# Five store buffers in the scans, a later and thinner load of lines, and a reordered first pyramid

**Trace summary.** One profiled execution on the slowest core, in us unless ns is written; L12 is line 12 of the kernel. 1 busy time (PEld: TensorE's weight loads), 2 busy tenths in 40 slices (PEclk: granted clock), 3 DMA queues, 4 the chain that ended last, 5 costly groups with the idle time before them and its releaser, 6 DMA issues.

```text
span 651.8 us, 18908 instructions; the slowest of 8 cores (640.8 to 651.8 us)
## 1 busy us (share of the span) xinstructions
PE 559.1 (86%) x7498; PEld 295.9 (45%) x7498; DVE 559.2 (86%) x1089; ACT 416.5 (64%) x795; POOL 290.4 (45%) x409
## 2 busy tenths in 40 slices
PE   1799988779977777999999989697899898988894
PEld 0277755544443555545454544353433333433342
DVE  3689995766787458999999999599999999999992
ACT  0477853544665356555555555253798989888896
POOL 0001012000002002544444444243799999999997
PEclk9799997999997999999999999799899999999998
DMA  8999961119923391566666665743355555655563
GB/s 235 261 296 281 330 241 66 69 41 310 331 77 85 83 194 44 154 167 160 174 160 184 171 167 152 193 119 106 112 182 179 179 183 175 187 173 185 173 191 116
DMA packets 97560, 112.19 MB, mean 172 GB/s; under 512 B 8896, under 2 KB 76224, under 8 KB 97344
## 3 DMA queue, kind: packets, MB, share of 16 engines
q1 hardware_dynamic: 97472, 110.99, 59.1%
HBM read 71.50 MB, written 38.54 MB: 169 GB/s over the span
## 4 chain that ended last, share of the span: by engine, by line
PE 26%; ACT 17%; issue 6%; SPq 6%; DMA 3%; DVE 2%; POOL 0%; ACTq 0%; POOLq 0%; DVEq 0%
PE ps L1825 16%; ACT modes L1889 7%; ACT s_cu L1875 6%; PE ps L1811 4%; PE ps L1817 3%; SPq L1627 3%; ACT tab L1889 2%; PE ps L1791 2%; SPq L205 2%; PE ps L1799 2%; DMA s_part<-modes 1%; SPq L1625 1%; DVE s_ncx L1713 1%; ACT modes L1887 1%; DMA s_part<-tab 1%
## 5 line engine op out<-in xcount | busy, mean ns | idle before, releaser
L1759 POOL TENSOR_TENSOR s_u<-low,images 128x256 f32<-128x256 f32 x224 | 163.6, 730 | 102.5 <-DVE low L1701 97.0
L1713 DVE TENSOR_TENSOR_SCAN s_ncx<-ps,images 128x512 f32<-128x512 f32 x112 | 135.8, 1213 | 0.1
L1723 DVE TENSOR_TENSOR_SCAN s_dx<-ps,s_ncx 128x255 f32<-128x255 f32 x192 | 120.7, 668 | 0.1
L1701 DVE SCALAR_TENSOR_TENSOR low<-s_u,ps 128x256 f32<-128x256 f32 x253 | 99.6, 394 | 12.7 <-PE ps L1791 8.6
L1875 ACT ACTIVATE s_cu<-s_u 128x512 f32<-128x512 f32 x127 | 80.1, 631 | 37.2 <-POOL s_u L1759 35.5
L1825 PE MATMUL ps<-s_cu,conv_w 64*64 64x256 f32 x1024 | 83.7, 397 | 19.1 <-ACT s_cu L1875 19.1
L1825 PE MATMUL ps<-s_ncx,conv_w 64*64 64x256 f32 x1024 | 79.8, 382 | 8.6 <-ACT tab L1885 4.3
L1765 POOL TENSOR_TENSOR modes<-modes,images 128x256 f32<-128x256 f32 x84 | 61.5, 732 | 3.7 <-ACT modes L1901 1.5
L1825 PE MATMUL ps<-s_dx,conv_w 64*64 64x256 f32 x768 | 59.7, 381 | 0.0
L1825 PEld LDWEIGHTS ps<-s_cu,conv_w 64*64 64x64 f32 x1024 | 30.2, 133 | 62.2 <-ACT s_cu L1875 57.7
L1885 ACT COPY modes<-ps 128x512 f32<-128x512 f32 x48 | 28.2, 587 | 38.2 <-PE ps L1825 20.4
(11 more groups left out here) (250 smaller groups left out, 1058.2 us busy)
## 6 DMA issues: line engine op xcount, KB each, us to landing
images<-in_x SPq DMA_DIRECT2D x16, 1024.0 KB, 14.1
images<-s_part SPq DMA_DIRECT2D x61, 256.0 KB, 2.9
out<-modes SPq DMA_DIRECT2D x48, 256.0 KB, 2.1
images<-in_L_real SPq DMA_DIRECT2D x16, 512.0 KB, 12.4
images<-in_L_imag SPq DMA_DIRECT2D x16, 512.0 KB, 15.7
images<-in_x SPq DMA_DIRECT2D x28, 256.0 KB, 4.3
s_part<-modes SPq DMA_DIRECT2D x46, 128.0 KB, 3.2
s_part<-modes SPq DMA_DIRECT2D x92, 64.0 KB, 3.0
```

The source lines that it names most:

```text
L1701: op = nc.vector.scalar_tensor_tensor(carry[at % 2][:, :], prev, 0.0, g, ALU.max, ALU.mult)
L1713: nc.vector.tensor_tensor_scan(line(m, ncx[i][:].rearrange("p r w -> p (r w)")), line(m, pg.ps[:, H_GATES[m % 2]]), line(m, xs[tile_of(m)] ...
L1723: op = nc.vector.tensor_tensor_scan(line(m, dx[i][:, r, 1:W]), line(m, pg.ps[:, H_GATES[m % 2], r * W:(r + 1) * W][:, body]), line(m, ncx[ ...
L1759: op = nc.gpsimd.tensor_tensor(u[i][:, r, :], carry[at % 2][:, :], x, ALU.subtract)
```

**Old kernel.**

| what | value |
|---|---|
| time, median of 3 (lowest, highest) | 651.3 us (649.78, 656.81) |
| the profiled execution's own time | 653.8 us |
| its span, slowest core (all cores) | 651.8 us (640.8 to 651.8) |
| busy, share of the span: TensorE, VectorE, ScalarE, GpSimd | 86%, 86%, 64%, 45% |
| DMA from issue to landing: 256 KB from in_x, 128 KB from in_x, 128 KB from s_corner | 4.3, 3.9, 2.9 us |
| granted TensorE clock, mean of core 0 | 0.971 |

**Task.**

```python
def reference(x, coefficients, projections, L3_conv_weights, L3_conv_conv_w, L3_conv_conv_b):
    x = x + spectral(_gn(x), L0)      # rfft2, mix 32x32 modes over the channels, irfft2
    x = x + _wavelet_pyramid(_gn(x))  # 3 levels: blur by [.25,.5,.25], every second row and column
    x = x + spectral(_gn(x), L2)
    x = x + scans(_gn(x))
    return x

def _dir_scan(xT, w_seq):             # out[i] = relu(w[i-1] * out[i-1] + x[i])
    ...

def scans(inp):
    w_up, w_down, w_left, w_right = jax.nn.sigmoid(weights)
    uc, dc = ...                      # _dir_scan down the rows, and up
    lc, rc = ...                      # _dir_scan along each row, both ways
    ctx = jnp.concatenate([lc, rc, uc, dc], axis=1)
    out = jnp.einsum('bkhw,ck->bchw', ctx, conv_w) + conv_b[None, :, None, None]
    return jnp.maximum(out, 0.0)
```

**Modification.**

- The scans' tiles leave by five buffers `z` in place of four; the fifth lies in the first stage's tables from column "D1" on.
- Four groups of lines are loaded ahead of the scans in place of three. In the scans half a group is loaded at the steps with m % 5 equal to 0 or 2, in place of every second step.
- The sums of the last two tiles (mean added, `x` subtracted) are one VectorE operation each, in place of a ScalarE operation and two of GpSimd.
- In the first stage the down table is issued between the two halves of the second unit; the first unit's turn and pyramid come ahead of the second unit's rows on TensorE; two matmuls of no use run ahead of the first rows, and one in a later stage; in the last unit VectorE subtracts the corner of the unit before it ahead of f3.

```diff
--- before.py
+++ after.py
@@ -128,10 +128,11 @@
         self.minus = self.ctx.enter_context(self.nc.sbuf_tensor("minus", [P, P], F32))
         self.alpha_in, self.minus_done = self.sem("alpha_in", True), self.sem("minus_done", True)
 
-    def keep_busy(self, n):
-
+    def keep_busy(self, n, cols=None):
+
+        lo, hi = cols or COL["EH"]
         for _ in range(n):
-            self.nc.tensor.matmul(self.ps[:, 6], self.t("ID"), self.t("EH"), start=True, stop=True)
+            self.nc.tensor.matmul(self.ps[:, 6], self.t("ID"), self.tab[:, lo:hi], start=True, stop=True)
 
     @staticmethod
     def wait(eng, sem, value):
@@ -168,7 +169,7 @@
 
 
     NX = 4
-    EARLY = 3
+    EARLY = 4
     VT = 2 * B * C
     FRONT = NT // 2 * VT
     CF = 2 * M * C
@@ -470,8 +471,8 @@
                                      ).then_inc(first_in[u] if u < SPLIT and hb == 0 else loaded[u % RING], 16)
                         if (u, hb) == (0, 0):
                             sp.dma_start(pg.tab[:, 0:first], consts[:, 0:first]).then_inc(pg.tab_in, 16)
-                    if u == 1:
-                        sp.dma_start(pg.tab[:, first:second], consts[:, first:second]).then_inc(pg.down_in, 16)
+                        if (u, hb) == (1, 0):
+                            sp.dma_start(pg.tab[:, first:second], consts[:, first:second]).then_inc(pg.down_in, 16)
                 sp.dma_start(pg.tab[:, second:], consts[:, second:]).then_inc(pg.consts_in, 16)
                 for iq in range(MQ):
 
@@ -514,17 +515,19 @@
 
                 pe.wait_ge(pg.tab_in, 16)
                 pe.wait_ge(ones_set, 1)
+                pg.keep_busy(2, (0, COL["ID"][1]))
                 for u in range(NU):
                     s, k = divmod(u, KU)
+                    if u == 1:
+                        fw.pe_turn(pe, 0)
+                        pyramid(0)
                     if u < SPLIT:
                         pe.wait_ge(first_in[u], 16)
                     pe.wait_ge(loaded[u % RING], landed(u))
                     fw.pe_rows(pe, u, lambda hb: R[:, u, hb])
-                    if u > 0:
+                    if u > 1:
                         fw.pe_turn(pe, u - 1)
-                    if u > 1:
                         fw.pe_unit_modes(pe, u - 2)
-                    if u > 0:
                         pyramid(u - 1)
                     if k == 1 and s > 0:
                         fw.pe_sums(pe, s - 1)
@@ -575,7 +578,7 @@
                     return nc.vector.scalar_tensor_tensor(a[:, :, 1:Q1 + 1], xr[:, :, 0:W:2], 2.0, a[:, :, 1:Q1 + 1],
                                                           ALU.mult, ALU.add)
 
-                def lines_of(u):
+                def lines_of(u, between=None):
 
                     xr = R[:, u].rearrange("p n c w -> p (n c) w")
                     a, b = f1[u % 2], f2[u % 2]
@@ -595,6 +598,8 @@
                     nc.vector.scalar_tensor_tensor(b[:, :, 1:Q2 + 1], a[:, :, 1:Q1:2], 2.0, b[:, :, 1:Q2 + 1],
                                                    ALU.mult, ALU.add).then_inc(f2_done, 1)
                     dve.wait_ge(f2_done, u + 1)
+                    if between:
+                        between(u - 1)
                     pg.wait(dve, down_done, 2 * u)
                     nc.vector.tensor_tensor(f3[:, :, :], b[:, :, 0:Q2 - 1:2], b[:, :, 2:Q2 + 1:2], ALU.add).then_inc(odds, 1)
                     summed[0] += 1
@@ -615,8 +620,11 @@
                 for u in range(NU):
                     if u >= SPLIT:
                         dve.wait_ge(loaded[u % RING], landed(u))
-                    lines_of(u)
-                    if u > 0:
+                    if u == NU - 1:
+                        lines_of(u, less_corner)
+                    else:
+                        lines_of(u)
+                    if 0 < u < NU - 1:
                         less_corner(u - 1)
                     if u > KU and u % KU == 1:
                         fw.dve_sums(dve, u // KU - 1)
@@ -1287,6 +1295,7 @@
                     fw.pe_rows(pe, u, lambda hb: dl[u % 2][:, :, :])
 
                 columns(0)
+                pg.keep_busy(1)
                 fields(0)
                 columns(1)
                 for u in range(NU):
@@ -1541,7 +1550,7 @@
     nc = pg.nc
     pg.phase()
     STEPS = 2 * NT
-    NU3, NS, NZ, NPT = 3, 4, 4, 4
+    NU3, NS, NZ, NPT = 3, 4, 5, 4
     LEAD = 3
     V_GATES, H_GATES = (0, 1), (2, 3)
     HALVES = [slice(h * (P // 2), (h + 1) * (P // 2)) for h in range(2)]
@@ -1579,8 +1588,10 @@
         turn = flat_low[:, 2 * W:3 * W]
         sts = sb("sts", [P, 3])
         flat_modes = modes[:].rearrange("p b q r m -> p (b q r m)")
-        z = [flat_modes[:, i * F:(i + 1) * F].rearrange("p (r w) -> p r w", r=RF) for i in range(NZ - 1)]
+        z = [flat_modes[:, i * F:(i + 1) * F].rearrange("p (r w) -> p r w", r=RF) for i in range(NZ - 2)]
         z.append(pg.t("EH").rearrange("p (r w) -> p r w", r=RF))
+        at = COL["D1"][0]
+        z.append(pg.tab[:, at:at + F].rearrange("p (r w) -> p r w", r=RF))
         wt = pg.conv_w
         ident, minus = pg.t("ID"), pg.minus
         parts_e = lines.all[:, lines.FRONT - GateParts.SIZE // 2:lines.FRONT].bitcast(BF16)
@@ -1593,11 +1604,11 @@
         carried, rows = pg.sem("s_carried"), pg.sem("s_rows")
         lined, scans_done = pg.sem("s_lined"), pg.sem("s_scans_done")
         clamped, mixed, z_done = pg.sem("s_clamped"), pg.sem("s_mixed"), pg.sem("s_z_done")
-        raised, summed = pg.sem("s_raised"), pg.sem("s_summed")
+        raised, summed, last_summed = pg.sem("s_raised"), pg.sem("s_summed"), pg.sem("s_last_summed")
         turned, gates_turned = pg.sem("s_turned"), pg.sem("s_gates_turned")
         stored = [pg.sem(f"s_stored{i}") for i in range(NZ)]
         part_in = [pg.sem(f"s_part_in{i}") for i in range(NPT)]
-        KEPT = 3
+        KEPT, LAST = 3, 2
 
         def dx_of(i, phase):
             return dx[i][:, :, phase:phase + W]
@@ -1627,7 +1638,10 @@
                         sp.dma_start(second[HALVES[1 - half]], zi[HALVES[half], 1, :]).then_inc(stored[m % NZ], 16)
 
                 def store_out(m):
-                    sp.wait_ge(summed, 2 * (m - NT + 1))
+                    if m < STEPS - LAST:
+                        sp.wait_ge(summed, 2 * (m - NT + 1))
+                    else:
+                        sp.wait_ge(last_summed, m - (STEPS - LAST) + 1)
                     sp.dma_start(rows_of(out, tile_of(m)), z[m % NZ].rearrange("p r w -> p (r w)")
                                  ).then_inc(stored[m % NZ], 16)
 
@@ -1640,8 +1654,11 @@
 
                 def load_half(m):
 
-                    g, r = m // XG + lines.EARLY, m % XG // RF
-                    if m % RF == 0 and g < NT // XG:
+                    if m % 5 not in (0, 2):
+                        return
+                    half = 2 * (m // 5) + (m % 5 == 2)
+                    g, r = half // RF + lines.EARLY, half % RF
+                    if g < NT // XG:
                         if g >= NT // XG - 2:
                             sp.wait_ge(y_done, NT // 2)
                         pg.wait(sp, lines.x_in[g % lines.NX], 96 * (g // lines.NX))
@@ -1743,6 +1760,11 @@
                     if ahead < STEPS:
                         for r in range(RF):
                             clamping(ahead, r)
+                for m in range(STEPS - LAST, STEPS):
+                    dve.wait_ge(z_done, m + 1)
+                    zi = z[m % NZ].rearrange("p r w -> p (r w)")
+                    nc.vector.scalar_tensor_tensor(zi, zi, sts[:, 0:1], xs[tile_of(m)].rearrange("p r w -> p (r w)"),
+                                                   ALU.add, ALU.subtract).then_inc(last_summed, 1)
 
             @block.gpsimd
             def _(pool):
@@ -1770,9 +1792,6 @@
                         next_row(m, a)
                         if m >= NT + 2:
                             sums(m - 2, a)
-                for m in range(STEPS - 2, STEPS):
-                    for r in range(RF):
-                        sums(m, r)
 
             @block.tensor
             def _(pe):
@@ -1911,10 +1930,9 @@
                     clamp(m)
                     if m + LEAD < NT:
                         x_copy(m + LEAD)
-                    if m > NT:
+                    if NT < m <= STEPS - LAST:
                         raise_mean(m - 1)
                     take(m)
-                raise_mean(STEPS - 1)
 
 
 def build(nc, ins, out):
```

**Forecast.** VectorE was taken to bound both places changed, with three queues deciding when it idles. 651.3 - 4.5 (first stage) + 1.5 (first sweep) - 1.4 (end) = 646.9 us; predicted 647, 8 times in 10 between 640 and 652.5.

**Outcome.** The kernel now needs 1.9% more time.

The changed kernel takes 665.4 us (median of 6; 662.73 the lowest) against 651.6 us for the kernel before (median of 6). Without the one execution of 708.8 us, the ratio of the mean times is 1.0191, with a 95% interval of 1.0141 to 1.0241. It is slower by 1.9%, where 647 us was predicted.

What follows compares the result with a forecast made beforehand.

Steps and rivals of the forecast that it cites:

- Forecast that the last groups come late: First sweep: the last group's second half comes about 7.5 us after TensorE wants it, the group before some 4.5 us.
- Forecast that VectorE's lead covers a part of TensorE's waits: First sweep: VectorE's lead covers a part of the late loads' delay, leaving 9 to 10 us of new idle.
- its strongest way to the other side: First sweep: both late groups stall in full, TensorE's clock drops behind each; 14 to 15 us new idle, near 653 us.
- The gain in the sweep: First sweep: fewer loads per step and a fifth buffer take away nearly all of about 8 us of VectorE idle.
- The first stage: Second unit's last part no longer waits 5.88 us for the first unit's pyramid; 4.5 us gained, VectorE without a gap.
- The end: One VectorE operation replaces a ScalarE wait of 1.02 us and GpSimd's 1.41 us; last store 1.4 us earlier.

**Why the prediction was wrong.**

**The main cause.** The change makes the kernel slower by 1.9% because its loads of lines end too late for TensorE in the first sweep. With only the loads put back as they were, the cores took 638.0 us at the median where the changed kernel's took 659.4 and the kernel before 647.0; with the loads alone changed they took 667.0. In the changed kernel a core's time from the first tile stored to the turn is 202.8 us in the mean, and 182.9 us with the same rhythm but one more group of lines loaded ahead of the scans, so the late loads cost about 20 us. The thinner rhythm, two halves of a group per five steps, issues the second halves of the last three groups at steps 47, 52 and 57, and TensorE starts on those groups at steps 49, 53 and 57 of the 64 of the sweep. On core 3 it stood still for 3.72, 5.43 and 8.31 us, and VectorE, which bounds the sweep, for 4.52, 6.69 and 10.34 us. With the same rhythm and one more group ahead of the scans, so that the last half goes out at step 52, the waits were gone from the sweep and the whole kernel took 642.8 us at the median of the cores.

**Forecast that the last groups come late: right, but one group short.** The forecast saw the load of step 57, wanted in step 57, and that of step 52, wanted in step 53, about 7.5 and 4.5 us late; they were 8.3 and 5.4 us late. It left out the load of step 47 for step 49. By its own sum, 7.5 us less two steps of 2.9 us, that one is 1.7 us late; it was 3.7 us late. Its last DMA took 5.1 us to land, with six DMAs of gate parts issued right behind it, where those of steps 52 and 57 took 4.2 us.

**Forecast that VectorE's lead covers a part of TensorE's waits: the step that failed.** It made 12 us of waits into 9 to 10 us of VectorE's idle. In fact 17.5 us of TensorE's waits made 21.6 us of idle on core 3 (19.4 in the mean of the eight cores); even the two waits that the forecast had, 13.7 us, made 17.0. At the last wait VectorE ran on for 3.1 us after TensorE had stopped (433.8 to 436.9 us); that is the lead. But from the landing of the lines to the gates that VectorE waits for, TensorE first had the transform and a whole mix to do, 5.1 us (442.14 to 447.27 us), at a clock that had fallen to 0.50. 8.3 - 3.1 + 5.1 = 10.3 us. At the full clock the same work took 2.3 us from the transform to the gate matmuls (425.19 to 427.51 us) and not 4.5 (442.14 to 446.62), so at the full clock the lead of 3.1 us would have paid for about this work and for none of the wait. The forecast had the falling clock only as its strongest way to the other side, with 14 to 15 us of idle and 653 us; it priced even that too low.

**The gain in the sweep, forecast at nearly all of 8 us of VectorE's idle: right.** ScalarE's waits for stored buffers went away entirely. The table gives the mean of the undisturbed cores (their number in brackets) of each kernel's profiled execution, in us:

| kernel (cores) | start to the end of the statistics | to the first tile stored | first sweep, to the turn | turn to the end |
|---|---|---|---|---|
| before (8) | 236.8 | 20.1 | 190.0 | 200.8 |
| changed (8) | 230.4 | 25.9 | 202.8 | 198.9 |
| changed, loads as before (6) | 231.9 | 20.4 | 187.3 | 198.8 |
| changed, old rhythm of loads, four groups ahead (4) | 231.2 | 25.2 | 186.4 | 199.6 |
| changed, thin rhythm, five groups ahead (2) | 229.9 | 28.6 | 182.9 | 199.0 |
| before with the new loads alone (6) | 235.9 | 26.1 | 203.3 | 200.9 |
| before with the fifth buffer alone (8) | 237.2 | 19.6 | 187.2 | 200.2 |
| before with the first stage's parts alone (8) | 231.5 | 19.9 | 191.2 | 200.5 |

With thin loads that come in time the sweep is 7.1 us shorter than before (190.0 to 182.9), and VectorE's idle in it falls from 6.4 to 0.0 us in the mean. The fifth buffer alone shortens the sweep by 2.8 us and the whole kernel by 3.9 (644.0 against 647.9 us). With the new loads and only four buffers ScalarE waits for no store either, and that sweep is as long as the changed kernel's (203.3 and 202.8 us), so nothing shows that the changed kernel has a use for its fifth buffer. Against the gain stood the new idle, and the sweep came out 15.6 us longer on core 3 and 12.8 in the mean, where the forecast had 1.5.

**A cost that the forecast's sum does not have at all: the fourth group ahead of the scans.** With four groups ahead but the loads in the old rhythm the cores took 642.7 us, 4.7 us more than with three, and the table shows the loss between the statistics and the first tile stored (25.2 against 20.4 us). In the changed kernel TensorE breaks off for 2.2 to 3.5 us on all eight cores, and on core 3 its granted clock is then down to 0.51 at the start of the scans (1.00 in the kernel before), so that a group of eight matmuls takes 1.13 in place of 0.66 us and the first tile is stored another 2.4 us later, reckoned from the scans' start.

**The first stage: a little too high, and right in size partly by luck.** 4.5 us were forecast, since VectorE would no longer wait 5.88 us for the first unit's pyramid and would then run without a gap. The first stage's parts alone gave 3.4 us (643.6 against 647.0). In the changed kernel the second unit starts its last part 4.5 us earlier in the mean, but on three cores VectorE has a new wait of 1.2 to 2.4 us in the third unit, and 3.7 us are left at the last unit. By the end of the statistics the lead has grown again, to 6.4 us in the changed kernel and 5.3 with those parts alone. The forecast had nothing for that, and which part brings it was not tried apart.

**The end: right.** 1.4 us were forecast from one VectorE operation in place of a wait for ScalarE and two operations of GpSimd. From ScalarE's last move of a tile to the end it is 1.5 us less on core 3.

**The sum.** On core 3, at the end of the scans' preparation the kernel was 5.0 us ahead; it lost 3.3 and 2.4 us around the scans' start to the fourth early group and 15.6 us in the first sweep, and won 2.3 us after the turn: 14.0 us in all. The gains of the forecast were there; the loss on the other side was sized at 9 to 10 us in place of more than 25 (21.6 of idle behind the late loads and 5.7 around the scans' start).

**What to carry to other kernels.**

When loads are spread thinner so that a queue keeps up, tabulate for every group the step that issues its last part against the step that first uses it, to the last group: here it was 7 steps for every group in the kernel before, and in the changed kernel it shrank by one step a group, from 11 for the first group loaded in the sweep to 0 for the last. The last three groups, at 2, 1 and 0 steps of 2.9 us, fell under the 7.5 us or so that store issues, load issues and the landing take (an estimate from their lines in the trace; the last load came 8.3 us late). A wait of the engine that feeds the bounding one is to be priced as wait minus lead plus the work that the feeding engine must still do before its product, at the clock that it will have then; on core 3 of this kernel that came to 1.2 us of idle per us of wait (21.6 of 17.5). A buffer more and a new order in the first stage were worth 3.9 and 3.4 us when timed alone and were hidden under three late loads, so parts of a change are timed apart; and as the thinner loads alone take away the same waits as the buffer, their gains do not add up. A load put ahead of a busy stretch is not free because its queue has time: the fourth group ahead cost 4.7 us.

**What the runs showed of the hardware that was not expected.**

- TensorE's break ahead of the scans sits at a fixed place in its instruction stream. In the kernel with the loads alone changed it comes after 240 of the 256 matmuls; in the three kernels that also have the three added matmuls of no use, which the profile counts as six, it comes after 234. Counted from the start of the kernel that is after 2618 recorded matmuls on every core of all four. The break is there on all cores of every kernel with four or five groups loaded ahead (2.0 to 3.6 us) and in none with three, and the profile calls it "issue": the profile shows nothing that TensorE waits for. On all 32 cores loads of lines issued ahead of it are still in flight when it begins.
- The trace's DMA packets, which are kept for the slowest core of each kernel, point to the fetch of TensorE's next instructions. Queue 8, of kind instruction, moves packets of 16 KB. In the four kernels without the break such a packet starts 3.2 to 3.8 us after the first of the 256 matmuls. In the four with it, it starts only after 7.1 to 8.2 us, which is 0.05 to 0.8 us after TensorE has stopped, and TensorE goes on 1.3 to 1.6 us after the packet's end. In the changed kernel TensorE stops at 239.38 us, the packet runs from 239.43 to 240.87, and TensorE goes on at 242.39. So the fetch comes late. That it is the loads which hold it up is argued from the number of groups, and was not tried apart; nor does the trace name the engine that queue 8 feeds.
- The Trainium skill, page "Runtime: NRT & Kernel Launch", section "Instruction fetch mechanics", says that an engine's sequencer fetches its instructions block by block by a DMA queue of its own while it executes, at a cost that is mostly hidden. This case's profile has such a queue (kind instruction, 59 packets, 0.97 MB), and the break of 2.0 to 3.6 us is a case in which the cost was not hidden, if the queue is TensorE's.
- Each of the three waits of 3.7 to 8.3 us dropped TensorE's granted clock toward its lower level: on core 3 the windows of 6 us at their ends (from 402, 420 and 438 us) show 0.59, 0.72 and 0.50, and groups of eight matmuls went from 0.61 to 1.08 us. The Trainium skill, page "TensorE: Matmul & The Clock Gate", section "HAM oscillation — how this bites in real kernels", describes this for a matmul loop that waits for its loads; this case's trace agrees.
